# A decoder on one core: the projection of the next keys lies between a chunk's second and third pair of tiles

## The chip, the cores and the metric

The kernel runs on one core of a Trainium2 chip. The engines that matter here are TensorE (PE, matmuls; PEld is its loading of weights), VectorE (DVE), ScalarE (ACT) and GpSimd (POOL); SyncE (SP) starts the DMAs. Each engine works through its own instructions in the order in which they are written, and waits for the others on semaphores. The metric is the time of one execution on the device in microseconds; it is the median of the runs shown.

## The reference

A decoder of two layers over x of 1024 tokens by 128, with a context of 6404 rows by 96. Each layer is self attention, attention on the context, and a network of eight experts, each behind a layer norm. The change lies in the second layer's attention on the context, with 16 heads of 64:

```python
q = query @ w_q
kv = context @ w_kv
k, v = jnp.split(kv, 2, axis=-1)
scores = jnp.einsum('bhqd,bhkd->bhqk', q, k) * SCALE
attn = jax.nn.softmax(scores, axis=-1)
out = jnp.einsum('bhqk,bhkd->bhqd', attn, v)
return out.transpose(0, 2, 1, 3).reshape(B, NQ, INNER) @ w_out + b_out
```

Here query is the normed x and context the 6404 rows. The softmax needs the largest score of each query; any value near the largest serves, since it is divided out again.

## The kernel before

`wide_heads_and_experts` (line 1897) does this attention and the last expert network. Heads are taken in pairs of two (two strips of 64 partitions), queries in halves of 512, which gives 16 units. The scores need a maximum per query before the exponential, and the maxima of a unit are found ahead of the unit: for the first one in a stage of its own, `first` (lines 1950 to 1954), and for later ones beside the work of the unit before.

The stage `first` is a list of items that TensorE, ScalarE and VectorE all walk through in the same order. What one item is:

- ("q", n): queries of unit n are projected into a bank of PSUM (line 2270). ScalarE copies them as q_hi (L2419), VectorE subtracts to get q_lo (L2517).
- ("k", 0, c): 512 keys, chunk c, likewise (L2277), then k_hi on ScalarE (L2422) and k_lo on VectorE (L2522). There are 13 chunks, the last key chunk is 384 wide.
- ("m", 0, c, qt): scores of a tile of 128 queries against chunk c, for both strips, so a pair of tiles in two banks (L2259). There are four to a chunk, qt 0 to 3. VectorE reduces the first pair straight from PSUM, one reduction for each strip (L2508). The other three are copied by ScalarE to bf16 in one of three staging tiles (L2414), and VectorE merges them into a running maximum (L2493). With the last chunk VectorE reduces the running maxima (L2497).
- ("t", 0): the maxima, put together by VectorE (L2478), are turned by TensorE (L2265).

Before, chunk c+1 of the keys stands ahead of the four pairs of chunk c.

PSUM has eight banks. The pairs go round three slots of two banks (lines 1997 to 1999), so each pair on TensorE waits for the pair three places earlier: for VectorE's reductions where that was a first pair, for ScalarE's copy where it was one of the others. So a fourth pair waits for the reductions of its own chunk's first pair, and a second pair for the copy of the third pair of the chunk before. The projections alternate between the last two banks and wait for the subtraction two projections earlier. A chunk's first pair also waits for its k_hi:

```python
if qt == 0:
    if c == 0:
        pe.wait_ge(hi_copied, hi_count[("q", n)])
    if n % HALVES == 0:
        pe.wait_ge(hi_copied, hi_count[("k", p, c)])
```

After `first` the main loop begins: scores in two halves (L2304), the maxima subtracted (L2317), the exponential on ScalarE (L2442), weighing of the values (L2330), with further items beside them.

Of the kernel before, what the change touches and what calls it, by code (L numbers as in the profile page):

```python
# [1896 lines left out]
def wide_heads_and_experts(nc, name, net_name, PS, ident, ctxT, xn, xnT, x, O, A, values, out):  # L1897
# [27 lines left out]
    QT = HALF // P  # L1925
# [22 lines left out]
    maxima = [("m", n, c, qt) for n in range(UNITS) for c in range(MF) for qt in range(QT)]  # L1948
    PER_UNIT = MF * QT
    first = [("q", 0), ("k", 0, 0), ("q", 1)]  # L1950
    for c in range(MF):
        first += [("k", 0, c + 1)] if c + 1 < KF else []
        first += maxima[c * QT:(c + 1) * QT]
    first += [("t", 0)]
    tiled, whole, taken, turned = [], [], PER_UNIT, 1
    for j in range(STEPS):
# [665 lines left out]
def decoder(nc, A, out):  # L2622
    with ExitStack() as stack:
# [14 lines left out]
        with ExitStack() as s_cross:  # L2638
# [93 lines left out]
            with ExitStack() as s0:  # L2732
# [11 lines left out]
                def follow(m, room, stage, run):  # L2744
# [76 lines left out]
                    def all_loads(sp):  # L2821
# [9 lines left out]
                            spare=add_bias, follow=follow, keys_ready=True)  # L2831

        wide_heads_and_experts(nc, "att2", "f1", PS, ident, ctxT, xn, xnT, x, O, A, values, out)


# [56 lines left out]
```

## Time and profile before

| What | Value |
|---|---|
| Median of 3 runs | 3898.38 us (3898.38 to 3899.41) |
| The profiled execution | 3895.49 us |
| Its span | 3893.8 us, 56497 instructions |
| Granted clock of TensorE, mean | 0.971 of 2.4 GHz |
| PE busy | 3541.3 us, 91% |
| DVE busy | 2730.8 us, 70% |
| POOL busy | 2368.2 us, 61% |
| ACT busy | 2140.2 us, 55% |
| Stage `first` | 1629.77 to 1702.33 us |

The shares are means over stages that differ much: TensorE is nearly full in the main loop of the wide attention and has gaps in the stage `first`. Which wait ends last there is read in that stage alone. In the rows below, the same names stand for tiles of the three kinds: att_k_hi and att_k_lo are keys, att_top_piece are maxima, and att_prob in lines L2414 and L2493 are staging tiles and running maxima that lie in the memory of the later probabilities. A granted clock of 1.00 is 2.4 GHz, 0.50 is 1.2 GHz.

### The profile page before, as it was taken

Reading aid. Unit: us, or ns where it says so; the run is one execution under the profiler, and the core shown is the slowest. Engines: PE = TensorE matmul, PEld = TensorE weight load, DVE = VectorE, ACT = ScalarE, POOL = GpSimd, SP = SyncE. Lnnn points to the kernel's source line nnn. Section 1 sums busy time; section 2 is a strip of 40 time slices with the busy share of each in tenths; the row PEclk is TensorE's granted clock in tenths of the full one; section 3 lists DMA queues with packets and bytes.
Section 4 is the critical chain, followed back from the end, with each engine's and each line's share of the span. In section 5 each row is a group of like instructions: output and inputs, shape, how many; then the busy total and the mean of one; then the engine's idle time right before and its main releaser. Section 6 shows DMA issues by size and latency. Waiting matters only on the chain.

```text
span 3893.8 us, 56497 instructions
## 1 busy us (share of the span) xinstructions
PE 3541.3 (91%) x20984; PEld 1448.0 (37%) x20984; DVE 2730.8 (70%) x4473; ACT 2140.2 (55%) x2535; POOL 2368.2 (61%) x1280
## 2 busy tenths in 40 slices
PE   5867888888888899889999999999999999999999
PEld 2331222222222244334444444444444444444444
DVE  5768888888888547666666666667666676676642
ACT  4757888888888744643444444444444444444422
POOL 3115656566565303037788878888888888889810
PEclk7969999999999999969999999999999999999999
DMA  4120001010001002500101001001110010012100
GB/s 131 52 47 5 1 10 26 1 25 11 1 1 31 21 5 87 202 9 24 29 27 29 27 28 29 27 28 28 29 29 27 28 29 27 28 44 79 32 0 6
DMA packets 74040, 126.44 MB, mean 32 GB/s; under 512 B 9875, under 2 KB 26341, under 8 KB 73093
## 3 DMA queue, kind: packets, MB, share of 16 engines
q1 hardware_dynamic: 73772, 122.82, 11.1%
q8 instruction: 173, 2.83, 0.3%
q14 instruction: 95, 0.78, 0.1%
HBM read 88.15 MB, written 34.64 MB: 32 GB/s over the span
## 4 chain that ended last, share of the span: by engine, by line
PE 51%; DVE 4%; ACT 2%; issue 1%; DMA 0%; SPq 0%; DVEq 0%; ACTq 0%
PE PS L2330 20%; PE PS L2304 11%; PE PS L2259 6%; PE PS L2317 5%; PE PS L2277 3%; DVE att_top_piece L2508 2%; DVE att_k_lo L2522 2%; PE PS L338 1%; ACT att_k_hi L2422 1%; PE PS L346 1%; PE PS L339 1%; PE PS L2270 0%; PE PS L2288 0%; PE PS L2282 0%; PE PS L2265 0%
## 5 line engine op out<-in xcount | busy, mean ns | idle before, releaser
L2168 POOL TENSOR_TENSOR att_total<-att_total,att_prob 128x1024 f32<-128x1024 f32 x597 | 1543.8, 2586 | 355.3 <-ACT att_prob L2442 307.4
L2442 ACT ACTIVATE att_prob<-PS 128x1024 f32<-128x1024 f32 x816 | 790.9, 1021 | 1007.5 <-PE PS L2317 1005.1
L2508 DVE TENSOR_REDUCE att_top_piece<-PS 128x1 f32<-128x512 f32 (+1 forms) x1586 | 987.9, 664 | 352.1 <-PE PS L2259 342.4
L1854 DVE TENSOR_REDUCE att_top_piece<-PS 128x1 f32<-128x512 f32 (+1 forms) x1485 | 926.6, 664 | 144.6 <-PE PS L1585 130.5
L1763 ACT ACTIVATE att_prob<-PS 128x1024 f32<-128x1024 f32 (+2 forms) x912 | 865.2, 1004 | 168.6 <-PE PS L1617 168.0
L2330 PE MATMUL PS<-att_prob,att_vals 128*64 128x512 f32 x3264 | 792.9, 606 | 3.7 <-issue 2.9
L1585 PE MATMUL PS<-cross_Kstack,cross_Qmax 49*128 49x512 bf16 (+1 forms) x1664 | 322.8, 388 | 175.0 <-DVE att_top_piece L1854 170.8
L1639 PE MATMUL PS<-att_prob,cross_Vst 128*32 128x512 f32 x3264 | 445.6, 608 | 0.4
L1487 POOL TENSOR_TENSOR att_stage<-att_stage,att_run 128x512 f32<-128x512 f32 x150 | 191.2, 1275 | 417.6 <-ACT att_stage L1742 417.6
L2259 PE MATMUL PS<-att_k_hi,att_q_hi 64*128 64x512 f32 (+1 forms) x1664 | 384.3, 460 | 63.1 <-DVE att_top_piece L2508 62.5
L1585 PEld LDWEIGHTS PS<-cross_Kstack,cross_Qmax 49*128 49x128 bf16 x1664 | 93.4, 93 | 673.6 <-DVE att_top_piece L1854 508.5
L2304 PE MATMUL PS<-att_q_hi,att_k_hi 64*128 64x512 f32 x1632 | 329.6, 397 | 0.0
L2304 PE MATMUL PS<-att_q_hi,att_k_lo 64*128 64x512 f32 x1632 | 326.3, 392 | 0.0
L2304 PE MATMUL PS<-att_q_lo,att_k_hi 64*128 64x512 f32 x1632 | 326.0, 392 | 0.0
L2259 PEld LDWEIGHTS PS<-att_k_hi,att_q_hi 64*128 64x128 f32 x1664 | 165.2, 190 | 426.6 <-issue 275.8
L2330 PEld LDWEIGHTS PS<-att_prob,att_vals 128*64 128x64 f32 x3264 | 197.8, 136 | 336.5 <-issue 330.1
L1617 PE MATMUL PS<-cross_Qscore,cross_Kstack 49*128 49x512 bf16 x1632 | 252.8, 381 | 8.8 <-ACT att_prob L1763 6.1
L2561 DVE TENSOR_TENSOR k_xn<-k_xn,att_prob 128x1024 f32<-128x1024 f32 x171 | 235.7, 1378 | 13.2 <-ACT att_prob L2442 12.2
L1489 POOL TENSOR_SCALAR att_stage<-att_stage 128x512 f32<-128x512 f32 x150 | 222.6, 1484 | 13.1
L2522 DVE TENSOR_TENSOR att_k_lo<-PS,att_k_hi 128x512 fp32r<-128x512 f32 (+1 forms) x104 | 70.8, 681 | 202.3 <-ACT att_k_hi L2422 202.3
L2317 PE MATMUL PS<-att_minus_max,att_key_ones 32*128 32x512 f32 x1632 | 207.3, 497 | 0.0
L1491 POOL TENSOR_TENSOR att_run<-att_run,att_stage 128x512 f32<-128x512 f32 x150 | 191.6, 1278 | 12.5
(314 smaller groups left out, 3240.1 us busy)
## 6 DMA issues: line engine op xcount, KB each, us to landing
att_vals<-values SPq DMA_DIRECT2D x192, 256.0 KB, 2.6
values<-att_prob SPq DMA_DIRECT2D x14, 1024.0 KB, 4.1
values<-cross_Vall SPq DMA_DIRECT2D x10, 1024.0 KB, 4.2
cross_Kstack<-kparts SPq DMA_DIRECT2D x36, 204.0 KB
f_w<-in_f_w SPq DMA_DIRECT2D x24, 256.0 KB, 3.6
kparts<-cross_Vst SPq DMA_DIRECT2D x24, 128.0 KB, 1.9
att_vals<-values SPq DMA_DIRECT2D x16, 192.0 KB, 2.3
k_ctxT<-in_ctxT SPq DMA_DIRECT2D x1, 2448.0 KB
```

The source lines that it names most:

```text
L1585: i = pe.matmul(PS[:, banks[item][s], 0:w], Qm[rows, g % 2, a, at:at + P], Kst[rows, g % 2, a, c * HALF:c * HALF + w], start=True, stop=Tr ...
L1617: i = pe.matmul(PS[:, 2 * (e % 2) + s, lo:HALF], Kst[rows, g % 2, a, kt * P:(kt + 1) * P], Qs[rows, g % 2, a, n % HALVES * HALF + lo:(n % ...
L1639: ins = pe.matmul(PS[r:r + 32, PV, lo:HALF], Vst[:, u % 2, kt, s, :], prob[:, j % RING, par, s, lo:HALF], start=(i == 0), stop=(kt + 2 >= ...
L1763: act.activation(prob[:, j % RING, par, :, lo:HALF], PS[:, 2 * (e % 2):2 * (e % 2) + 2, lo:HALF], ACT.Exp, scale=scale).then_inc(exped, 1)
L1854: dve.tensor_reduce(top_piece[:, n % 2, s * QT + qt, c:c + 1], PS[:, banks[item][s], 0:w], AX, ALU.max).then_inc(dve_freed, 1)
L2168: pool.tensor_tensor(so_far, so_far, prob[0:rows, j % RING, :, :], ALU.add).then_inc(summed, 1)
L2259: ins = pe.matmul(PS[:, bank_of(item, s), 0:w], q_hi[n % QBUFS][strip(s), qt * P:(qt + 1) * P], k_hi[p % 2][strip(s), c * HALF:c * HALF + ...
L2304: pe.matmul(PS[:, b + s, :], k[p % 2][strip(s), keys], q[n % QBUFS][strip(s), :], start=start, stop=False, tile_position=(s * DH2, 0))
L2317: i = pe.matmul(PS[:, 2 * b + s, :], key_ones[r:r + 32, kt // (KT - 1), :], minus_max[r:r + 32, n % 2, :], start=False, stop=True, tile_po ...
L2330: i = pe.matmul(PS[strip(s), PV, :], vals[:, value_slot(n, kt // 4), kt % 4, strip(s)], prob[:, j % RING, s, :], start=(kt == 0), stop=(kt ...
L2442: act.activation(prob[:, j % RING, :, :].rearrange("p a b -> p (a b)"), PSf[:, b:b + 2 * HALF], ACT.Exp, scale=scale).then_inc(exped, 1)
L2508: dve.tensor_reduce(top_piece[:, n % 2, s * QT + qt, c:c + 1], PS[:, bank_of(item, s), 0:w], AX, ALU.max).then_inc(dve_freed, 1)
```

## The change

The item ("k", 0, c+1) is put behind the first two pairs of chunk c instead of ahead of all four. The list `first` is read by three engines, so its three parts (projection, copy, subtraction) move on all of them. Numbers of fills and of pairs, and so their banks and staging tiles, stay.

```diff
     first = [("q", 0), ("k", 0, 0), ("q", 1)]
     for c in range(MF):
+
+        tiles_of_chunk = maxima[c * QT:(c + 1) * QT]
+        first += tiles_of_chunk[:2]
         first += [("k", 0, c + 1)] if c + 1 < KF else []
-        first += maxima[c * QT:(c + 1) * QT]
+        first += tiles_of_chunk[2:]
     first += [("t", 0)]
```

The lines below the change move by three (L2277 becomes L2280).

TensorE at the beginning of the stage, before: the first keys, queries of the second half, the second keys, the four pairs (eight matmuls) of chunk 0, the third keys.

```order
L2277 MATMUL PS<-k_ctxT,att_wk 128x512
L2270 MATMUL PS<-k_xnT,att_wq 128x512
L2277 MATMUL PS<-k_ctxT,att_wk 128x512
L2259 MATMUL PS<-att_k_hi,att_q_hi 128x512 x8
L2277 MATMUL PS<-k_ctxT,att_wk 128x512
```

The same place on TensorE now:

```order
L2280 MATMUL PS<-k_ctxT,att_wk 128x512
L2273 MATMUL PS<-k_xnT,att_wq 128x512
L2262 MATMUL PS<-att_k_hi,att_q_hi 128x512 x4
L2280 MATMUL PS<-k_ctxT,att_wk 128x512
L2262 MATMUL PS<-att_k_hi,att_q_hi 128x512 x8
```

The eight matmuls between two projections are now the third and fourth pair of one chunk and the first and second of the next.

VectorE in the second chunk and at the start of the third, before: subtraction (L2522), two reductions of the first pair, three merges.

```order
L2522 TENSOR_TENSOR att_k_lo<-PS,att_k_hi 128x512
L2508 TENSOR_REDUCE att_top_piece<-PS 128x1 x2
L2493 TENSOR_TENSOR att_prob<-att_prob 128x1024 x3
L2522 TENSOR_TENSOR att_k_lo<-PS,att_k_hi 128x512
L2508 TENSOR_REDUCE att_top_piece<-PS 128x1 x2
```

The same place on VectorE now:

```order
L2511 TENSOR_REDUCE att_top_piece<-PS 128x1 x2
L2496 TENSOR_TENSOR att_prob<-att_prob 128x1024
L2525 TENSOR_TENSOR att_k_lo<-PS,att_k_hi 128x512
L2496 TENSOR_TENSOR att_prob<-att_prob 128x1024 x2
L2511 TENSOR_REDUCE att_top_piece<-PS 128x1 x2
```

The subtraction has moved from ahead of the reductions to behind the first merge; ScalarE's k_hi likewise stands behind the copy of the second pair.

## Rows read from the trace of the kernel before

**Rows 1.** Windows of the trace: length, busy time by engine, PEclk granted, DMA, GB/s
```profile
1629.77:1702.33 72.56, 52.41 (x134) 20.01 (x134) 51.82 (x82) 46.08 (x54) 2.35 (x1) 0.59 0.05 14
1635.05:1648.70 13.65, 8.50 (x35) 3.30 (x34) 9.37 (x15) 11.27 (x13) 0.00 (x0) 1.00 0.01 2
1648.70:1697.15 48.45, 38.04 (x94) 14.67 (x94) 36.02 (x58) 33.01 (x38) 0.00 (x0) 0.50 0.00 0
1697.15:1706.73 9.58, 4.83 (x20) 3.14 (x20) 5.05 (x8) 1.20 (x2) 0.00 (x0) 0.50 0.00 0
1706.73:1713.56 6.83, 5.51 (x30) 3.15 (x30) 5.15 (x8) 2.70 (x3) 2.37 (x1) 0.75 0.00 0
1713.56:1730.63 17.07, 16.78 (x96) 7.35 (x92) 8.93 (x14) 7.59 (x9) 13.53 (x6) 1.00 0.06 17
```

**Rows 2.** Chain of waits, one chunk at 1.2 GHz: start us, us, what
```profile
1657.47 2.02 PE PS L2277 x2
...
1659.51 0.60 ACT att_k_hi L2422
...
1660.14 0.14 DVE att_k_lo L2522
...
1660.75 1.29 DVE att_top_piece L2508 x2
...
1662.08 0.80 PE PS L2259 x2
1662.88 2.02 PE PS L2277 x2
```

**Rows 3.** Timeline, TensorE, same chunk: start, us, what, [idle before, releaser]
```profile
1657.40 2.07 PE L2277 MATMUL PS<-k_ctxT,att_wk 96*128 96x512 f32 x2
1659.40 1.65 PE L2259 MATMUL PS<-att_k_hi,att_q_hi 64*128 64x512 f32 x6
1662.08 0.80 PE L2259 MATMUL PS<-att_k_hi,att_q_hi 64*128 64x512 f32 x2 [1.03 <-DVE att_top_piece L2508]
1662.81 2.08 PE L2277 MATMUL PS<-k_ctxT,att_wk 96*128 96x512 f32 x2
```

**Rows 4.** Timeline, ScalarE, end of the same chunk
```profile
1662.92 1.02 ACT L2414 ACTIVATE att_prob<-PS 128x1024 bf16<-128x1024 f32 x1 [0.31 <-PE PS L2259]
1664.92 0.60 ACT L2422 ACTIVATE att_k_hi<-PS 128x512 fp32r<-128x512 f32 x1 [0.98 <-PE PS L2277]
```

**Rows 5.** Timeline, TensorE, one chunk at 2.4 GHz
```profile
1643.37 1.12 PE L2277 MATMUL PS<-k_ctxT,att_wk 96*128 96x512 f32 x2
1644.43 0.96 PE L2259 MATMUL PS<-att_k_hi,att_q_hi 64*128 64x512 f32 x6
1647.11 0.50 PE L2259 MATMUL PS<-att_k_hi,att_q_hi 64*128 64x512 f32 x2 [1.72 <-DVE att_top_piece L2508]
1647.54 1.12 PE L2277 MATMUL PS<-k_ctxT,att_wk 96*128 96x512 f32 x2
```

**Rows 6.** Timeline, ScalarE, fourth pair's copy of that chunk
```profile
1647.65 1.02 ACT L2414 ACTIVATE att_prob<-PS 128x1024 bf16<-128x1024 f32 x1 [0.51 <-PE PS L2259]
```

**Rows 7.** Timeline, VectorE, the same chunk
```profile
1645.17 0.69 DVE L2522 TENSOR_TENSOR att_k_lo<-PS,att_k_hi 128x512 fp32r<-128x512 f32 x1
1645.77 1.28 DVE L2508 TENSOR_REDUCE att_top_piece<-PS 128x1 f32<-128x512 f32 x2
1646.97 1.28 DVE L2493 TENSOR_TENSOR att_prob<-att_prob 128x1024 bf16<-128x1024 bf16 x2
```

**Rows 8.** Timeline, VectorE: reductions of chunks 0, 3 and 10, and the end
```profile
1637.44 1.28 DVE L2508 TENSOR_REDUCE att_top_piece<-PS 128x1 f32<-128x512 f32 x2
...
1649.94 1.28 DVE L2508 TENSOR_REDUCE att_top_piece<-PS 128x1 f32<-128x512 f32 x2
...
1687.77 1.28 DVE L2508 TENSOR_REDUCE att_top_piece<-PS 128x1 f32<-128x512 f32 x2
...
1701.90 0.43 DVE L2478 TENSOR_REDUCE att_top<-att_top_piece 128x8 f32<-128x104 f32 x2
```

## The prediction

> **What bounds the kernel now.** I first read the windows of the trace around the code that the change touches [rows 1]. It runs once, from 1629.77 to 1702.33 us: 72.6 of 3893.8 us of span, or 1.9%. So a gain is some tens of per cent of this short stage or it is nothing. TensorE was granted 2.4 GHz (1.00) from 1635.05 to 1648.70 and 1.2 GHz (0.50) from there to 1706.73. The second window is 48.45 us long and holds most of the thirteen chunks, so the half clock is the normal case here, and each price is needed at both levels.
>
> Next the chain of waits, for one chunk at the half clock [rows 2]. It goes round once in 5.41 us (1657.47 to 1662.88): the projection of the next keys on PE 2.02, its first copy on ACT 0.60, a moment of its subtraction on DVE, the two reductions of the chunk's first tile pair 1.29, the fourth tile pair on PE 0.80, and the next projection. No engine is full in that time: the projection and the reductions, which have nothing to do with each other, are in series because DVE's order puts k_lo ahead of the reductions, and because the fourth pair needs the two banks that the reductions free.
>
> Last the timeline of the three engines, for the prices. At the half clock [rows 3, 4]: projection to next PE instruction 2.00 (1657.40 to 1659.40); three tile pairs take 1.65 and one 0.80, so a further one costs (1.65 - 0.80)/2 = 0.43; pair to projection 0.73 (1662.08 to 1662.81); start of a pair to the start of its copy on ACT 0.84 (1662.08 to 1662.92); the copy 1.02; and 0.05 from an end on another engine to PE's start (reductions end 1662.03 and PE starts 1662.08). At the full clock [rows 5, 6]: projection 1.06, pair to projection 0.43, pair to copy 0.54. A chunk took 4.17 there (1643.37 to 1647.54), along k_lo, reductions, fourth pair and its copy. DVE's prices are the same at both clocks [rows 7]: k_lo 0.60 to the next, reductions 1.20, two merges 1.28, so 0.64 for one.
>
> **The change, part by part.** Nothing is added or removed: twelve projections, twelve copies k_hi and twelve subtractions k_lo (and no DMA) move behind the chunk's second pair on PE, ACT and DVE alike. The banks keep their users, since fills and maxima are numbered apart. What is new in the queues: on ACT, the copies of pairs three and four stand behind k_hi, which waits for the projection; on DVE, two merges and the next chunk's reductions stand behind k_lo; on PE, pairs three and four stand behind the projection. What waits for these: a pair on PE waits for the copy three pairs earlier.
>
> *Half clock.* The old loop is cut, as the reductions now start when the first pair is there, and run beside the projection. The next loop I find: projection 2.00, third pair to its copy 0.84, copy 1.02, hop 0.05 to the second pair of the next chunk (which takes that pair's banks), 0.73 to the next projection. Sum 4.64, against 5.41 (5.40 on the mean of seven chunks, below). Below it the floors: PE's own work, 2.00 + 0.73 + three further or new pairs at 0.43 to 0.60, about 4.0; the loop reductions 1.33, fourth pair 0.84, copy and hop 1.07, merge 0.64, together 3.88; DVE's own work 3.65. Above it the worst of this kind: k_hi and both late copies between the projection and the second pair: projection to k_hi 2.11 (1657.40 to 1659.51), k_hi to what follows 0.63 (to 1660.14), two copies 2.04, hop 0.05, pair to projection 0.73, in all 5.56. I take 4.64, since only the third pair's copy gates the second pair, and keep 4.0 and 5.56 for the range.
>
> *Full clock.* The same loop is 1.06 + 0.54 + 1.07 + 0.43 = 3.10, so DVE's own work bounds: 0.60 + 1.20 + 3 x 0.64 = 3.72, less some overlap between neighbours: 3.65.
>
> *The sum*, by the start of each chunk's reductions [rows 8]. Chunk 0 starts at 1637.44 now, because its reductions stand behind the second k_lo; afterwards that k_lo (0.60) and the second projection (1.06) are no longer ahead of it, and partly lay beside each other: between 0.6 and 1.06, I take 0.8. Chunks 0 to 3, full clock, 3 x (4.17 - 3.65) = 1.6. Chunk 3 starts at 1649.94 now, 1.2 after the fall of the clock, and 1.3 before it with 2.5 gained, so it runs at 3.65 and not 4.64: 1.0. Chunks 3 to 10 took 37.83/7 = 5.40 each: 7 x (5.40 - 4.64) = 5.3. From chunk 10 on (1687.77 to 1702.33) there is one narrow projection left and then DVE alone with merges and last reductions: 0, give or take 0.5. Together 8.7 us.
>
> What comes behind waits for DVE's last reduction and starts 8.7 us earlier as it is. TensorE is there at 1.2 GHz and half idle (busy 4.83 of 9.58 us up to 1706.73), and falls once more before 1713.56, where the mean is 0.75 [rows 1]; I take the same, and 2 us either way for a fall more or less.
>
> The profiled execution took 3895.5 us (its span 3893.8 and 1.7 around it); less 8.7 it is 3886.8. The median of the runs, 3898.4, lies 2.9 above that execution, so I predict 3898.4 - 8.7 = 3889.7 us. That is 0.22% faster. About 0.2%, 7.8 us, is what a measurement of this kernel can tell from no change.
>
> **Rivals.** *TensorE keeps the full clock.* Before the fall PE was busy 8.50 of 13.65 us, 62% [rows 1]; with the 4.17 - 1.72 = 2.45 us of work of a chunk [rows 5] in 3.65 it is 67%, in shorter gaps. Then chunks 3 to 10 take 3.65: 7 x 1.75 = 12.2, the last two chunks gain 0.8 each, and with 0.8 and 1.6 it is 16.2: 3882 us. Against it: PE was busy 38.04 of 48.45 us, 79%, at 1.2 GHz and the clock did not rise; from 1713.56 it was busy 16.78 of 17.07 and kept 2.4 GHz. The new stage lies between these two. It may also hold for part of the stage, with a time in between.
>
> The Trainium skill (TensorE: Matmul & The Clock Gate, "What's actually happening") says the throttled clock is the default and activity releases it. By that rule a denser PE is a reason for the full clock and for the 3882 of this rival; the trace agrees only in that the denser stretch behind this stage had it.
>
> *No gain at the half clock.* The loop closes through both copies at 5.56, as above: 7 x (5.40 - 5.56) = -1.1, and with 0.8 + 1.6 a gain of 1.3 is left: 3897 us. For it: ACT's k_hi already waits 0.98 us for the projection with ACT idle [rows 4], and from now on two copies wait with it. Against it: the fourth pair's copy is needed by the third pair of the next chunk only, behind the next projection.
>
> The Trainium skill (same page, "Architectural detail: the array is 16× 32×32, not 1× 128×128") says that ACT and DVE run their queues strictly in order. That speaks for this rival, since ready work never passes a waiting k_hi. By that rule alone the time would be the 3897 of the longer loop; the rows agree that the queue is in order, and give 4.64 for who needs which copy.
>
> *The clock falls at once.* If the new order shows a long PE gap in chunks 0 to 2, all chunks run at 4.64: chunks 0 to 3 lose 3 x 0.47 = 1.4 and the 1.0 is gone: gain 0.8 - 1.4 + 5.3 = 4.7, 3893.7 us.
>
> *Slower: the main loop starts at the half clock and stays there.* Its place is the stage from 1703 on, where PE is full at 2.4 GHz (16.78 of 17.07), so each us of the old time done at 1.2 GHz takes another us. To be over 0.2% slower it has to eat 8.7 + 7.8 = 16.5 us, so some 17 us of work in 33 us at 1.2 GHz; it would read 3907. For it: this stage itself stayed low for 58 us. Against it: before, the main loop, once full, had its clock back within 6.83 us in which the mean was 0.75.
>
> **Chances.** The forecast (fall of the clock near 1649, loop 4.64) 57%, within 3886 and 3892; full clock for all or most of it 27%; no gain at the half clock 7%; fall at once 5%; slower 4%. Of the forecast's 57 some 13 lie under 7.8 us of gain, as its margin is 1 us and its working is good to about 1.5: faster 0.44 + 0.27 = 0.71, within 0.2% 0.13 + 0.07 + 0.05 = 0.25, slower 0.04. The range has to hold the first two and the fall at once: 3880.5 to 3894.5.
>
> **What would show it.** In the changed profile the projections (now line 2280) at 1.2 GHz start 4.64 apart; the first pair's reductions no longer wait behind k_lo; PE's second pair waits for a copy on ACT, and its fourth pair hardly for DVE; at 2.4 GHz DVE is without gaps at about 3.65. The end of the last reductions into att_top (1702.33 now) moves to about 1693.5. I am wrong if the projections stay over 5.2 apart, if the granted clock between 1649 and 1690 is not 0.50, or if the main loop does not keep the gain.

## The result

The changed kernel takes 3880.05 us (median of five runs), the kernel before 3898.38 us (3891.05 to 3902.02) in the same comparison. The ratio is 0.9953, with a 95% interval of 0.9941 to 0.9965: 18.3 us, 0.47% faster. Four runs of the changed kernel took 3873.1 to 3882.99 us; the fifth, of 4475 us at a mean granted clock of 0.743, is left out of the ratio. The forecast was 3889.7 us, within 3880.5 and 3894.5: the sign is right, the gain is twice what was forecast, and the time lies just below the range. It is close to the 3882 us of the rival "TensorE keeps the full clock", which had 27%.

The first part of the page of the changed kernel, with the line of the granted clock out of its second part (40 slices of the span, in tenths):

```profile
span 3878.3 us, 56497 instructions
...
PE 3527.5 (91%) x20984; PEld 1443.4 (37%) x20984; DVE 2729.9 (70%) x4473; ACT 2137.6 (55%) x2535; POOL 2368.3 (61%) x1280
...
PEclk7969999999999999999999999999999999999999
```

The span fell from 3893.8 to 3878.3 us with the same 56497 instructions. PE is busy 13.8 us less (3541.3 before): the two matmuls of a projection take 1.12 us at 2.4 GHz and 2.07 at 1.2 GHz [rows 5, 3]. DVE, whose two reductions take 1.28 us at either level [rows 8], has its old 2730 us.

Windows of the changed kernel's trace (columns as in rows 1): the stage `first`, then its stretch at full clock, the same from where the clock fell before, and the stretch at half clock behind it.

```profile
1631.13:1686.47 55.34, 36.47 (x134) 14.09 (x134) 49.54 (x82) 43.52 (x54) 2.35 (x1) 0.90 0.06 19
1636.04:1680.41 44.37, 30.97 (x127) 12.14 (x126) 42.46 (x71) 41.20 (x51) 0.00 (x0) 1.00 0.00 1
...
1648.70:1680.41 31.71, 20.51 (x88) 8.43 (x88) 31.71 (x54) 29.31 (x37) 0.00 (x0) 1.00 0.00 0
...
1680.41:1690.65 10.24, 4.62 (x20) 3.16 (x20) 5.92 (x11) 1.71 (x3) 0.00 (x0) 0.50 0.01 2
```

The stage took 72.56 us before [rows 1] and takes 55.34 now, 17.2 less, and 1.00 is granted until 1680.41, just ahead of the last score pair of the stage, where it had ended at 1648.70. VectorE's busy time between 1648.70 and 1680.41 equals the length of the window: it is now the bound. Of the 17.2 us the profiled pair shows 15.5 in the span, since the stage begins 1.36 us later (1631.13 against 1629.77), as the granted clock of earlier stages differs a little (0.57 against 0.53 from 50 to 100 us). What lies behind the stage is as it was: 3893.8 - 1702.33 = 2191.5 us before, 3878.3 - 1686.47 = 2191.8 now.

The timeline of TensorE in the changed kernel, from one chunk's second pair to the next projection:

```profile
1647.83 0.50 PE L2262 MATMUL PS<-att_k_hi,att_q_hi 64*128 64x512 f32 x2
1649.48 0.96 PE L2262 MATMUL PS<-att_k_hi,att_q_hi 64*128 64x512 f32 x6 [1.15 <-DVE att_top_piece L2511]
1650.38 1.13 PE L2280 MATMUL PS<-k_ctxT,att_wk 96*128 96x512 f32 x2
```

And VectorE, the same chunk (L2511 reductions, L2496 merges, L2525 the subtraction k_lo):

```profile
1648.14 1.28 DVE L2511 TENSOR_REDUCE att_top_piece<-PS 128x1 f32<-128x512 f32 x2
1649.34 0.68 DVE L2496 TENSOR_TENSOR att_prob<-att_prob 128x1024 bf16<-128x1024 bf16 x1
1649.94 0.68 DVE L2525 TENSOR_TENSOR att_k_lo<-PS,att_k_hi 128x512 fp32r<-128x512 f32 x1
1650.54 1.28 DVE L2496 TENSOR_TENSOR att_prob<-att_prob 128x1024 bf16<-128x1024 bf16 x2
...
1673.34 1.27 DVE L2511 TENSOR_REDUCE att_top_piece<-PS 128x1 f32<-128x512 f32 x2
...
1686.04 0.43 DVE L2481 TENSOR_REDUCE att_top<-att_top_piece 128x8 f32<-128x104 f32 x2
```

No row of VectorE shows an idle time in brackets: its instructions touch, and a chunk takes (1673.34 - 1648.14)/7 = 3.60 us. TensorE still waits for the reductions, 1.15 us in a chunk of 3.60, where it was 1.72 in 4.17 [rows 5].

### The profile page after: what moved, and what is told of

The parts are those of the page before. It is cut to its first block, busy times and chain, and to the rows that moved or that the text cites. A ratio compares the mean times of both kernels' runs of the same rounds, so it can differ in the third digit from the quotient of the medians.

```text
span 3878.3 us, 56497 instructions
## 1 busy us (share of the span) xinstructions
PE 3527.5 (91%) x20984; PEld 1443.4 (37%) x20984; DVE 2729.9 (70%) x4473; ACT 2137.6 (55%) x2535; POOL 2368.3 (61%) x1280
## 4 chain that ended last, share of the span: by engine, by line
PE 51%; DVE 5%; ACT 2%; issue 1%; DMA 0%; SPq 0%; DVEq 0%; ACTq 0%
PE PS L2333 20%; PE PS L2307 12%; PE PS L2262 6%; PE PS L2320 5%; PE PS L2280 3%; DVE att_top_piece L2511 2%; DVE att_k_lo L2525 2%; PE PS L338 1%; PE PS L346 1%; PE PS L339 1%; ACT att_k_hi L2425 1%; PE PS L2273 0%; DVE att_prob L2496 0%; PE PS L2291 0%; PE PS L2285 0%
## 5 line engine op out<-in xcount | busy, mean ns | idle before, releaser
L2511 DVE TENSOR_REDUCE att_top_piece<-PS 128x1 f32<-128x512 f32 (+1 forms) x1586 | 988.5, 665 | 352.3 <-PE PS L2262 342.6
L2262 PE MATMUL PS<-att_k_hi,att_q_hi 64*128 64x512 f32 (+1 forms) x1664 | 376.0, 448 | 62.0 <-DVE att_top_piece L2511 60.6
L2564 DVE TENSOR_TENSOR k_xn<-k_xn,att_prob 128x1024 f32<-128x1024 f32 x171 | 235.8, 1379 | 13.2 <-ACT att_prob L2445 12.3
L2525 DVE TENSOR_TENSOR att_k_lo<-PS,att_k_hi 128x512 fp32r<-128x512 f32 (+1 forms) x104 | 70.7, 680 | 193.1 <-ACT att_k_hi L2425 193.1
```

The source lines that it names most:

```text
L2262: ins = pe.matmul(PS[:, bank_of(item, s), 0:w], q_hi[n % QBUFS][strip(s), qt * P:(qt + 1) * P], k_hi[p % 2][strip(s), c * HALF:c * HALF + ...
L2511: dve.tensor_reduce(top_piece[:, n % 2, s * QT + qt, c:c + 1], PS[:, bank_of(item, s), 0:w], AX, ALU.max).then_inc(dve_freed, 1)
```

## The experiments

The full clock was forecast as a rival, so the question is which part of the gain is the clock and which the shorter loop, and what keeps the clock up.

**VectorE's order alone.** One list for each engine; only VectorE's has the projection's part behind the second pair. TensorE and ScalarE keep the order of before.

```diff
-    first = [("q", 0), ("k", 0, 0), ("q", 1)]
...
+    def first_order(at):
...
+            items += tiles_of_chunk[:at]
+            items += [("k", 0, c + 1)] if c + 1 < KF else []
+            items += tiles_of_chunk[at:]
...
+    first, first_act, first_dve = first_order(0), first_order(0), first_order(2)
```

> Only VectorE's order is the changed one (k_lo behind the chunk's first merge); TensorE and ScalarE keep the order of before. Theory A (what bound the stage before was k_lo ahead of the reductions in VectorE's queue, and a VectorE without gaps then keeps TensorE dense enough for 2.4 GHz): the chunk falls to 3.6 us at 2.4 GHz, the stage ends as with the whole change, about 3880 us. Theory B (the cut alone, with the clock falling as before): 4.9 us a chunk at 1.2 GHz, about 3892. Rival C (the place of the projection on TensorE is what counts): 4.2 and 5.4 us a chunk as before, 3898.

Measured: 3881.81 us (3877.35 to 3885.17) against 3895.55, ratio 0.9967 (0.9955 to 0.9979). The windows of the stage and of its full clock:

```profile
1636.68:1692.57 55.89, 35.90 (x134) 14.18 (x134) 49.46 (x82) 45.11 (x54) 2.35 (x1) 0.90 0.06 18
1641.90:1686.30 44.40, 30.02 (x127) 12.19 (x126) 41.94 (x70) 42.59 (x50) 0.00 (x0) 1.00 0.00 1
```

TensorE, one chunk:

```profile
1656.00 1.13 PE L2282 MATMUL PS<-k_ctxT,att_wk 96*128 96x512 f32 x2
...
1659.17 0.50 PE L2264 MATMUL PS<-att_k_hi,att_q_hi 64*128 64x512 f32 x2 [1.15 <-DVE att_top_piece L2513]
1659.60 1.13 PE L2282 MATMUL PS<-k_ctxT,att_wk 96*128 96x512 f32 x2
```

The stage takes 55.9 us, a chunk 3.60, the wait is 1.15: all as in the changed kernel. So the move of k_lo in VectorE's queue suffices for the stage; the moves on TensorE and ScalarE are not needed for it. By the medians it gains 13.7 us where the whole change gained 18.3, and the two intervals overlap; the profiled execution comes to its stage 5.5 us later than the changed kernel's (1636.68 against 1631.13), a difference that lies ahead of all the moved work.

**TensorE's and ScalarE's order alone.** The same lists the other way round: `first_order(2), first_order(2), first_order(0)`.

> The opposite half: TensorE and ScalarE have the changed order, VectorE the old one (k_lo ahead of the reductions). Theory A: the reductions now wait for a projection that itself stands behind two pairs, so the loop is longer than before: about 4.9 us a chunk at 2.4 GHz, 6.2 at 1.2 GHz; slower than before, 3900 to 3913 us. Rival C: 3.6 to 4.6 us a chunk, 3880 to 3890.

Measured: 3911.3 us (3903.67 to 3914.29), ratio 1.0035 (1.0021 to 1.0049), slower than before. The clock was up for 10.3 us and down for 75.1. At 1.2 GHz the projections are 6.26 apart (1661.52 to 1667.78, TensorE):

```profile
1661.52 2.07 PE L2282 MATMUL PS<-k_ctxT,att_wk 96*128 96x512 f32 x2
...
1666.20 1.65 PE L2264 MATMUL PS<-att_k_hi,att_q_hi 64*128 64x512 f32 x6 [1.88 <-DVE att_top_piece L2513]
1667.78 1.22 PE L2282 MATMUL PS<-k_ctxT,att_wk 96*128 96x512 f32 x1
```

VectorE there:

```profile
1664.26 0.69 DVE L2527 TENSOR_TENSOR att_k_lo<-PS,att_k_hi 128x512 fp32r<-128x512 f32 x1 [1.74 <-ACT att_k_hi L2427]
1664.87 1.28 DVE L2513 TENSOR_REDUCE att_top_piece<-PS 128x1 f32<-128x512 f32 x2
```

VectorE stands at k_lo, whose projection is issued late now, with the reductions queued behind it, and TensorE's fourth pair waits for these. Projection and reductions are in series, as the prediction read in rows 2, and the series has become longer.

**The clock alone.** The kernel before, and in TensorE's gap ahead of a chunk's fourth pair the projection that comes next is already done once, into its own bank, and then done again at its place; nothing waits for the added one. The result is the same.

```diff
+                again = ("k", 0, item[2] + 2) if item[0] == "m" and item[3] == 3 else None
+                if again in first_bank:
+                    wait_first(first_user[again])
+                    c = chunk(again[2])
+                    pe.matmul(PS[:, first_bank[again], 0:c.stop - c.start], wk[:, 0, :], ctxT[0:DC, c],
+                              start=True, stop=True)
```

> The kernel before with each of the projections 2 to 12 computed once more, into its own bank, in TensorE's gap ahead of a chunk's fourth pair; no other engine does anything more. If gaps on TensorE are what lets its clock fall near 1649: the clock stays at 2.4 GHz, the loop stays at 4.17 us a chunk and the stage ends some 9.7 us earlier, about 3888.5 us: the clock's share of the gain by itself. If the clock falls anyway: the repeated projection lies in the loop at 1.2 GHz, 6.3 us a chunk, about 3912.

Measured: 3885.6 us (3882.24 to 3890.75), ratio 0.9976 (0.9966 to 0.9986): with more work, faster than before. Stage, and full clock:

```profile
1632.14:1695.04 62.90, 47.20 (x156) 17.45 (x156) 50.46 (x82) 46.00 (x54) 2.36 (x2) 0.91 0.05 17
1637.50:1688.70 51.20, 41.07 (x149) 15.32 (x148) 42.88 (x70) 43.40 (x50) 0.00 (x0) 1.00 0.00 1
```

TensorE:

```profile
1649.93 1.12 PE L2277 MATMUL PS<-k_ctxT,att_wk 96*128 96x512 f32 x2
...
1651.88 1.12 PE L2340 MATMUL PS<-k_ctxT,att_wk 96*128 96x512 f32 x2
1653.66 0.50 PE L2259 MATMUL PS<-att_k_hi,att_q_hi 64*128 64x512 f32 x2 [0.66 <-DVE att_top_piece L2514]
1654.10 1.12 PE L2277 MATMUL PS<-k_ctxT,att_wk 96*128 96x512 f32 x2
```

The chunk keeps its old 4.17 us (1649.93 to 1654.10), but at the full clock to the end; the wait is 0.66 instead of 1.72. The stage takes 62.9 us instead of 72.6. So the clock by itself is worth 9.7 us, and the shorter loop at the full clock a further 62.9 - 55.3 = 7.6, counted in this order.

**A pause, to bring the clock down.** The changed kernel with five more copies on ScalarE ahead of the copy of chunk 3's second pair, into tiles that are written later; the result is the same. TensorE has a gap there once.

```diff
+                    if item == ("m", 0, 3, 1):
+                        for spot in [prob[:, i, :, :] for i in (3, 4, 5)] + [total[:, i, :, :] for i in (0, 1)]:
+                            act.activation(spot, PS[:, b:b + 2, 0:w], ACT.Copy)
```

> The changed kernel with one pause: ahead of the copy of chunk 3's second pair ScalarE makes five more copies of 1024 columns into unused memory, 4.7 to 5.1 us, in which TensorE runs out of banks and stands. Theory A with a lasting fall: the clock falls to 1.2 GHz and stays there, the chunks behind the pause take the forecast's 4.64 us, nine of them 9.4 us more, and with the pause about 3895 us. If TensorE's denser order also brings the clock back: 3.6 us again after a few chunks, only the pause is lost, 3885 to 3888.

Measured: 3890.9 us (3886.56 to 3894.65), ratio 0.9989 (0.9979 to 0.9998). Its stage, and the stretch at half clock:

```profile
1633.43:1701.11 67.68, 53.08 (x134) 19.55 (x134) 51.81 (x82) 49.52 (x59) 2.37 (x2) 0.63 0.05 15
1655.80:1707.00 51.20, 42.59 (x112) 17.43 (x112) 40.17 (x64) 33.05 (x40) 0.00 (x0) 0.50 0.00 0
```

TensorE, its gap in the pause and the loop at the half clock:

```profile
1656.09 1.62 PE L2262 MATMUL PS<-att_k_hi,att_q_hi 64*128 64x512 f32 x4 [3.60 <-ACT att_k_hi L2428]
...
1657.65 2.08 PE L2280 MATMUL PS<-k_ctxT,att_wk 96*128 96x512 f32 x2
...
1661.57 0.79 PE L2262 MATMUL PS<-att_k_hi,att_q_hi 64*128 64x512 f32 x2 [0.27 <-ACT att_prob L2420]
1662.29 2.07 PE L2280 MATMUL PS<-k_ctxT,att_wk 96*128 96x512 f32 x2
```

The clock falls in the gap of 3.60 us, at 1655.80, and stays down for 51.2, until behind the end of the stage. The loop then takes 4.64 us (1657.65 to 1662.29, and so on), through the second pair's wait for a copy on ScalarE: the forecast's loop, to the hundredth. The step that was wrong was not this price. The stage is 12.3 us longer than the changed kernel's (67.68 against 55.34): 4.2 in the chunk with the pause, nearly all the rest from the half clock behind it. The fall is the lasting one of the expectation, but the time is 4 us below its 3895, in a comparison in which the kernel before took 3895.55.

**The same pause, and TensorE without gaps behind it.** The pause together with the repeated projections.

> The changed kernel with the pause of ScalarE in chunk 3, and each of the projections 2 to 12 computed once more on TensorE ahead of a chunk's fourth pair. Theory A (how densely TensorE works decides whether it has its clock, in both directions): the clock falls with the pause, but at 1.2 GHz the repeated projection fills TensorE (4.0 + 2.0 us of work, 6.0 to 6.3 us a chunk), so it comes back within one or two chunks, and the rest runs at 3.6 us: the pause of 4.8 us and some 3 to 5 us, about 3889 us, below the pause alone although there is more work. Rival D (once fallen, the clock stays low until the main loop): seven chunks at 6.0 to 6.3 us, about 3902.

Measured: 3902.94 us (3887.15 to 3909.47) against 3897.87, ratio 1.0009 (0.9995 to 1.0022). One chunk on TensorE, and in the window the whole stretch at half clock:

```profile
1657.36 2.07 PE L2280 MATMUL PS<-k_ctxT,att_wk 96*128 96x512 f32 x2
1659.37 0.79 PE L2262 MATMUL PS<-att_k_hi,att_q_hi 64*128 64x512 f32 x2
1660.09 2.07 PE L2343 MATMUL PS<-k_ctxT,att_wk 96*128 96x512 f32 x2
1662.09 1.65 PE L2262 MATMUL PS<-att_k_hi,att_q_hi 64*128 64x512 f32 x6
1663.67 2.07 PE L2280 MATMUL PS<-k_ctxT,att_wk 96*128 96x512 f32 x2
```

```profile
1654.70:1716.20 61.50, 54.26 (x120) 20.42 (x120) 38.81 (x62) 33.43 (x40) 0.00 (x0) 0.50 0.00 0
```

My idea that a TensorE without gaps gets the clock back fell, and the 3902 of rival D came: from 1655.81 to 1704.36 no row of TensorE shows a wait (busy 48.52 of 48.55 us), and 0.50 was granted for 61.5 us. One of the ten runs seems to have got the clock back early or kept it (3887.15 us, mean clock 0.977, against 0.969 to 0.974 in the others); the profile is of another run.

**Another place: behind the first pair, behind the third.** In two kernels the projection stands, on all three engines, behind the chunk's first pair (`[:1]`, `[1:]`) or behind its third.

```diff
-        first += tiles_of_chunk[:2]
+        first += tiles_of_chunk[:1]
...
-        first += tiles_of_chunk[2:]
+        first += tiles_of_chunk[1:]
```

> The projection of the next keys behind a chunk's first pair instead of its second, on all three engines. Theory A: VectorE has the same work and no k_lo ahead of the reductions, so 3.6 us a chunk at 2.4 GHz and the time of the change, 3878 to 3882 us; if the clock falls, 4.64 us a chunk and about 3889. Rival C (the place of the projection on TensorE counts): a time between before and the change.

> The projection behind a chunk's third pair, on all three engines. Theory A: again 3.6 us a chunk at 2.4 GHz, 3878 to 3882 us, as VectorE's work is the same; if the clock falls, 4.64 and about 3888. Rival C: slower than the change, since the first pair of the next chunk waits for a k_hi that comes later.

Measured: behind the first 3884.2 us (3879.52 to 3891.49), ratio 0.9966 (0.9955 to 0.9976); behind the third 3879.52 us (3877.71 to 3880.48), ratio 0.9953 (0.9938 to 0.9968). Behind the third it is the changed kernel once more: a chunk of 3.60 us, all at the full clock, with TensorE's idle time in two parts of 0.43 and 0.46. Behind the first the median lies between before and the change, as rival C has it, but the runs differ, with mean clocks from 0.971 to 0.978, and the slowest of them, the profiled one, is the case that I had forecast for the change. The window at its fall, and TensorE there:

```profile
1647.30:1657.40 10.10, 9.58 (x24) 3.60 (x24) 8.61 (x15) 6.88 (x9) 0.00 (x0) 0.50 0.00 1
```

```profile
1647.46 1.22 PE L2262 MATMUL PS<-att_k_hi,att_q_hi 64*128 64x512 f32 x4 [1.42 <-DVE att_top_piece L2511]
1648.61 2.07 PE L2280 MATMUL PS<-k_ctxT,att_wk 96*128 96x512 f32 x2
...
1652.53 0.79 PE L2262 MATMUL PS<-att_k_hi,att_q_hi 64*128 64x512 f32 x2 [0.27 <-ACT att_prob L2417]
1653.25 2.07 PE L2280 MATMUL PS<-k_ctxT,att_wk 96*128 96x512 f32 x2
```

The clock falls in the gap of 1.42 us, at 1647.30, and from there the chunks take 4.64. Here, too, a TensorE with hardly a gap does not get it back: it was busy 34.67 of 35.28 us from 1653.25 to 1688.53, at 0.50. The fastest two runs (3879.5 us, mean clock 0.978) look like the changed kernel with its full clock, so that the clock, and not the loop, would make the runs differ; the trace is of the slowest run alone, so this is read from the mean clocks and not shown.

**The pause, and more score pairs behind it.** As in the pause, and the third pair's two matmuls are issued five times into their own banks, in every chunk. The result is the same.

```diff
-                    for s in range(2):
+                    for s in [0, 1] * (5 if alone and qt == 2 else 1):
```

> The changed kernel with the pause in chunk 3, and in the first stage each third pair's two matmuls issued five times into the same two banks (the last time counts); no repeated projections. Theory E (what TensorE does, not only that it is busy, decides whether it gets its clock back: score matmuls did so at the head of the main loop, two-pass projections in the run before did not): back at 2.4 GHz within some chunks of the pause, then 3.6 us a chunk, 3884 to 3890 us. Rival D (in this stage a fallen clock stays low whatever fills TensorE): 5.7 to 6.3 us a chunk at 1.2 GHz, about 3900.

Measured: 3888.82 us (3885.64 to 3896.29) against 3898.5, ratio 0.9973 (0.9962 to 0.9984). Windows at the half clock and behind it:

```profile
1658.30:1665.10 6.80, 6.53 (x21) 3.01 (x19) 4.28 (x7) 4.04 (x5) 0.00 (x0) 0.50 0.00 0
1665.10:1695.80 30.70, 25.73 (x138) 12.36 (x138) 28.53 (x47) 25.07 (x32) 0.00 (x0) 1.00 0.00 1
```

The clock fell at 1658.30, about 1 us behind the end of TensorE's gap of 3.65 us in the pause (1657.26), and came back after 6.8 us. One of the eight runs, of 3896.29 us at a mean clock of 0.974, lies apart from the others (3885.64 to 3890.64, 0.976 to 0.98). The time expected was met; the chunk of 3.6 was not: the projections are 4.04 apart (1669.08 to 1673.12), since the repeats lie ahead of the third pair's copy, for which the second pair waits. In the kernel with the pause and repeated projections TensorE is full too; what differs is what it does: many score pairs here, repeated projections there.

**Score pairs at the stage's end.** In the changed kernel the clock falls at 1680.41, in TensorE's wait of 1.01 us ahead of its last pair; then TensorE waits 4.74 us while VectorE finishes the maxima:

```profile
1681.29 0.59 PE L2262 MATMUL PS<-att_k_hi,att_q_hi 64*128 64x260 f32 x2 [1.01 <-DVE att_top_piece L2511]
1686.62 1.09 PE L2268 MATMUL PS<-k_ident,att_top 128*128 128x128 f32 x4 [4.74 <-DVE att_top L2481]
```

Ten unneeded score pairs go into this second wait; the result is the same. The changed kernel ran again beside it.

```diff
+                if item == ("t", 0):
+                    for fill in first_fills[-2:]:
+                        wait_first(fill)
+                    for s in [0, 1] * 10:
+                        pe.matmul(PS[:, 7 - s, :], q_hi[0][strip(s), 0:P], k_hi[0][strip(s), 0:HALF], start=True,
+                                  stop=True, tile_position=(s * DH2, 0))
```

> The changed kernel with ten unneeded score pairs on TensorE in the 4.74 us in which it waits for VectorE's last reductions, ahead of the turning of the maxima. If the main loop's head is bound by TensorE at 1.2 GHz: the turning and the first two scores run at 2.4 GHz and what follows them comes 1.5 to 3 us earlier, 3876 to 3879 us. If it is bound by VectorE and ScalarE there: no change against the changed kernel, 3880.

> The changed kernel once more, beside the others on one chip, for the clock of each of its runs. If its clock is safe in the stage: every run's mean granted clock is 0.975 or more and its time below 3885 us. If it falls in some runs: those have 0.971 to 0.974 and 8 to 10 us more, near the forecast's 3889.

Measured: 3873.1 us (3870.64 to 3881.76), ratio 0.9934 (0.9917 to 0.9951), against 3878.67 (3877.17 to 3880.97), ratio 0.9945 (0.993 to 0.9959), for the changed kernel. Windows with the pairs:

```profile
1678.60:1685.40 6.80, 5.47 (x25) 4.02 (x26) 5.90 (x11) 1.09 (x2) 0.00 (x0) 0.50 0.00 0
1685.40:1712.70 27.30, 24.01 (x147) 11.92 (x147) 16.14 (x26) 11.48 (x13) 18.71 (x8) 1.00 0.08 21
```

TensorE, from the added pairs to the first score of the main loop:

```profile
1679.83 4.47 PE L2343 MATMUL PS<-att_k_hi,att_q_hi 64*128 64x512 f32 x20
1684.79 0.92 PE L2268 MATMUL PS<-k_ident,att_top 128*128 128x128 f32 x4 [0.48 <-DVE att_top L2487]
1685.64 0.50 PE L2307 MATMUL PS<-att_q_hi,att_k_hi 64*128 64x512 f32 x2
```

ScalarE's second pair of exponentials with the pairs, and, in the second fence, in the changed kernel without them:

```profile
1692.36 1.94 ACT L2451 ACTIVATE att_prob<-PS 128x1024 f32<-128x1024 f32 x2 [2.42 <-PE PS L2320]
```

```profile
1696.94 1.94 ACT L2445 ACTIVATE att_prob<-PS 128x1024 f32<-128x1024 f32 x2 [3.65 <-PE PS L2320]
```

The clock has fallen at 1678.60, ahead of the added pairs; it is back at 1685.40, ahead of the first score, and stays for 27.3 us. From the end of the maxima (1684.64; 1686.47 without the pairs) the second pair of exponentials starts after 7.72 us instead of 10.47. From the end of the maxima to the end of the span it is 2187.3 us, against 2191.8 in the changed kernel's profile and 2190.5 in its second one. So the traces show 3.2 to 4.5 us. The median is 5.6 us lower, but in the profiled executions the stage also begins some 2 us earlier (1629.26, against 1631.13 and 1631.67), which the pairs cannot have caused. One run of six is above all five of the changed kernel's beside it, and the two intervals against the kernel before overlap: it is the fastest kernel here by its median and by the trace, and not by more than the runs can tell for sure.

## Why the prediction was wrong, step by step

**What bounds the stage: right.** That projection and reductions are in series by VectorE's order is shown from both sides: moving VectorE alone gives the whole gain of the stage (55.9 us against 55.3), moving the others alone costs 15.8 us (3911.3 against 3895.55).

**The price of the loop at 2.4 GHz: right.** 3.65 was forecast, with VectorE as the bound; it is 3.60, with VectorE without gaps. A merge takes 0.60 us from start to start (1649.34 to 1649.94) where 0.64 was read; the forecast's overlap between neighbours is that difference.

**The price of the loop at 1.2 GHz: right, though the changed kernel never ran it.** 4.64 was forecast; the kernel with the pause and the one with the projection behind the first pair show 4.64, with the wait where it was put. With it falls the rival of 5.56, in which k_hi and both late copies stand in the loop.

**The clock: the step that failed.** "The forecast (fall of the clock near 1649, loop 4.64) 57%": the moment of the fall was taken over from the old trace into the new order, and with it the 4.64 for chunks 3 to 10. The clock did not fall before 1680.41, and these chunks took 3.60. That the clock is not 0.50 between 1649 and 1690 was named beforehand as a sign of error, and it came. By terms, from the starts of the reductions [rows 8] and their answers above and at 1637.76 (chunk 0):

| Term | Forecast, us | Measured, us |
|---|---|---|
| Start of the stage to chunk 0 | 0.8 | 7.67 - 6.63 = 1.04 |
| Chunks 0 to 3 | 1.6 | 12.50 - 10.38 = 2.12 |
| Chunks 3 to 10, with the crossing | 1.0 + 5.3 | 37.83 - 25.20 = 12.63 |
| Chunk 10 to the end | 0 | 14.56 - 13.13 = 1.43 |
| Sum | 8.7 | 17.2 |

Of the 8.5 us that are missing, 6.3 are in the third term, which was worked out for the half clock, and 1.4 in the fourth, which was put at 0. With the half clock both would have held: in the kernel with the pause the loop is 4.64, and chunk 10 to the end takes 14.84 us (1686.27 to 1701.11), against 14.56 before. The remaining 0.8 lie in the first two terms, at the full clock. (By the prediction's own 0.8 + 1.6, chunk 3 would have begun 1.2 us before the fall, not 1.3 with 2.5 gained; the sum is the same.) The rival's 0.8 + 1.6 + 12.2 + 1.6 = 16.2 has the third and the fourth term right to within half a us.

The mistake was in the weighing. The stretch that spoke against the full clock, TensorE at 1.2 GHz from 1648.70 to 1697.15 without a rise, showed that a fallen clock stays down; it was no sign that a clock that is up will fall. The two are different questions, as the pause shows: the same order of work ran at the full clock in the changed kernel and at the half clock for 51.2 us behind one gap. For whether it falls, the rows to look at were those of TensorE while its clock was up. Its wait ahead of the fourth pair was to become shorter, as the rival itself says, and the kernel with that wait filled kept its clock. The changed kernel's other nine runs have mean clocks from 0.975 to 0.979; those of the kernel before, in the first comparison beside the experiments, have 0.969 to 0.974.

The Trainium skill (TensorE: Matmul & The Clock Gate, "What's actually happening") has activity as what releases the throttle. In the prediction it stood on the side of the right rival. The kernel with the filled gap agrees for a clock that is up (51.2 us held, where before it fell after 13.65). For a clock that is down the kernel with the pause and the repeated projections does not: 61.5 us without a release, with TensorE busy for 54.26 of them; the kernel with the pause and more score pairs does, after 6.8 us. Where they differ, the measurement decides.

**The end and the main loop: right.** Nothing behind the stage changed (2191.5 and 2191.8), so the rival on the slower side did not come. The forecast end of the maxima, 1693.5, was 1686.47.

What stays open: why the clock falls when it does. In the kernel before it fell at 1648.70, with TensorE at work, 1.59 us behind the end of a wait of 1.72 [rows 5, 1]; in one run with the projection behind the first pair inside a wait of 1.42; in the changed kernel not until 1680.41, though its chunks have waits of 1.15 and the last full one 1.37. The runs give the cases and no rule. And why repeated projections hold a clock that is up but brought a fallen one back in at most one run of ten, where repeated score pairs brought it back after 6.8 us in the profiled run: I changed the kind of work and, with it, the number and shape of the matmuls, and did not try these apart.

## What to carry to other kernels

Where TensorE has its full clock for only a part of a stage, price the stage at both levels, and give the levels chances by what TensorE does while the clock is still up, not by what it did once it was down. A wait in one engine's in-order queue can be worth more in clock than in time: here 9.7 of 17.2 us came with the clock, and a filler in TensorE's gap bought these without touching the loop. Before moving an item on all engines, ask which queue needs it: here it was VectorE's alone.

## What the runs showed of the hardware

One gap of TensorE, 3.60 us at one place, cost the full clock for 51.2 us, although the loop behind it is the one that ran at the full clock where no such gap came. A TensorE kept full did not by itself get it back: 61.5 us at 0.50 with repeated projections, back after 6.8 us with repeated score pairs. And useless work made a kernel faster: the kernel before by 0.24% with projections done twice. For the changed one, with ten pairs into banks that nobody reads any more, the traces show 3.2 to 4.5 us, and the runs leave it open.
